# Two rows of every edge tile fetched by SyncE, and an expert stage outside a block

## The chip, the cores and the metric

The kernel runs on one core of a Trainium2 chip. The core has five engines with an instruction stream of their own: TensorE (PE) multiplies matrices, VectorE (DVE) and ScalarE (ACT) work elementwise, GpSimd (POOL) here mostly issues indirect transfers, and SyncE (SP) issues plain transfers and waits. They meet only through semaphores. Transfers from every engine run on the same 16 DMA engines. The metric is the device time of one execution in microseconds (us).

## What is computed

A graph layer and then a mixture of experts, on 3125 nodes of 256 features, 50000 edges (sorted by target node), 8 edge types and 8 experts of width 1024, all in float32:

```
# graph layer on xn = layernorm(x)
sums, cnt = segment sums of xn[src], 1 by (dst, type)
mean = sums / max(cnt, 1)
x1 = x + relu(sum over types r: mean[:, r] @ W[r] + xn @ W_root + bias)
# experts on z = layernorm(x1), normalised once more inside
p = softmax(z @ Wr + br); two best experts, weights made to sum to 1
h = gelu((zn * ln_g[e] + ln_b[e]) @ W1[e] + b1[e])
out = x1 + sum over the two experts: weight * (h @ W2[e] + b2[e])
```

## The kernel before

It runs in four stages. Each is a `with nc.Block()`, in which every engine has a body of its own, and at whose exit all engines meet at a barrier: every engine executes a DRAIN, then they exchange semaphores. GpSimd's DRAIN waits until its transfers are done with.

1. Projection (block at L231). The product of a node with a type's matrix is taken before the sum over edges: for 25 tiles of 128 nodes TensorE computes xn @ W[r] for all eight types, and SyncE stores the results to `y_table` in main memory, one row of 256 floats (1 KB) for each (node, type). Beside it VectorE works out the tables for the edges: `row_idx` holds, for edge number p of tile t, the row of `y_table` that it needs (partition p, column t; `keep_rows`, L569), and further tables say which blocks of 128 nodes a tile of 128 edges touches and with which weight 1 / cnt.
2. Gather (block at L771, from some 159 to 652 us in the profile). The 50000 edges are 391 tiles of 128 (`ET`). GpSimd fetches one tile with one indirect transfer (L786): 128 rows of `y_table`, named by a column of `row_idx`, into slot (t + 1) % 32 of a ring `gathered` of 32 tiles. Tiles go in pairs (`UNIT = 2`). Before a pair GpSimd waits until the ring has room, that is until `summed` has reached t + 2 - 32 + 24 (the number of 24 covers the tiles that span more than one block). SyncE waits for a pair's gathers by `rows_in` and adds to `tiles_in` (L777). TensorE goes through 415 (tile, block) pairs (`PAIRS`): it waits for `hots_weighed`, for the tile by `tiles_in`, and for a free result bank, and multiplies a weighted one-hot of the targets (`hot_w`, made by VectorE at L851 six pairs ahead, in a ring of `HOTS` buffers) with the gathered rows (L841). VectorE adds the result to the block's rows of `acc` (L865). TensorE reads the tiles' numbers eight at a time into registers (L819) and prepares them with register operations (L838, L841). In the same stage ScalarE loads the experts' weights in 64 pieces (L800) and rounds them to float16, VectorE takes the rest, and TensorE adds the root product in its first 50 pairs.
3. Router (block at L953): the residual, the second layer norm, the two best experts of each node, and the slots in which each expert's nodes stand.
4. Experts (block at L1258, 56 tiles). GpSimd gathers a tile's nodes (L1272), TensorE computes both products (L1347, L1358, L1360), ScalarE the gelu, and GpSimd scatters the weighted result with addition into `out` (L1284). SyncE only waits for all scatters, `y_added`, at the end. After the block the program is over.

The order of the work is written out by hand: each engine's body is a list of instructions, unrolled, and what an engine does next is what stands next in its body. Transfers issued by SyncE go through SyncE's own queue, in the order of its body.

Of the kernel before, what the change touches and what calls it, by code (L numbers as in the profile page):

```python
# [30 lines left out]
P = 128  # L31
F32, F16 = mybir.dt.float32, mybir.dt.float16
# [5 lines left out]
ds = bass.ds  # L38
# [16 lines left out]
def build(nc, a, out):  # L55
# [24 lines left out]
    with ExitStack() as whole:  # L80
# [44 lines left out]
        RING = 32  # L125

# [8 lines left out]
        with ExitStack() as s2:  # L135
# [61 lines left out]
            p_edge = ps("p_edge", s2)  # L197

# [32 lines left out]
            with nc.Block() as block:  # L231
                @block.sync
                def _(sp):
# [42 lines left out]
                    for t in range(NT - 1):  # L276
# [9 lines left out]
                        if t == 1:  # L286
                            load_x(3)
                        if t == 7:
                            sp.dma_start(wroot32[:], a["L0_gnn_W_root"].rearrange("(c k) o -> k c o", k=P)
                                         ).then_inc(wg_loaded[NY], 16)  # L290
# [180 lines left out]
                def _(dve):  # L471
# [96 lines left out]

                    def keep_tiles():  # L569
                        dve.wait_ge(tile_made, 1)  # L570
                        V.tensor_scalar(tile_need[:], p_edge[:, 0:PW], 1.0, None, ALU.add).then_inc(tile_kept, 1)
# [82 lines left out]
                    for t in range(NT):  # L654
# [44 lines left out]
                        if t == 14:  # L699
                            weight_lo(NY)  # L700
                        if t == 15:
                            keep_carried()
                            add_carried(ahead, 0, at_first)
# [27 lines left out]
        with ExitStack() as s3:  # L731
            UNIT, HOTS, SUMS = 2, 8, 4
# [16 lines left out]
            rows_in = [sem(f"edge_rows_in{u}") for u in range(UNITS)]  # L749
            hots_weighed, summed, added = sem("hots_weighed"), sem("summed"), sem("added")  # L750
# [20 lines left out]
            with nc.Block() as block:  # L771
                @block.sync
                def _(sp):
                    for t in range(0, ET, UNIT):
                        n = min(UNIT, ET - t)
                        sp.wait_ge(rows_in[t // UNIT % UNITS], 16 * (UNIT * (t // RING) + n))
                        sp.sem_inc(tiles_in, n)  # L777

                @block.gpsimd
                def _(pool):  # L780
                    for t in range(ET):
                        if t % UNIT == 0 and t + UNIT > RING:
# [4 lines left out]
                            out=gathered[:, (t + 1) % RING, :], out_offset=None, in_=y_table[:, :],  # L787
                            in_offset=bass.IndirectOffsetOnAxis(ap=row_idx[:, t:t + 1], axis=0),
# [115 lines left out]
        with ExitStack() as s4:  # L904
# [33 lines left out]
            used, token = arr("used", [ST]), arr("token", [ST])  # L938
            unused = arr("unused", [ST])
# [275 lines left out]
        with ExitStack() as s5:  # L1215
# [42 lines left out]
            with nc.Block() as block:  # L1258
                @block.sync
                def _(sp):  # L1260
                    sp.wait_ge(y_added[0], 16 * (ST // 2))
                    sp.wait_ge(y_added[1], 16 * (ST // 2))

                @block.gpsimd
                def _(pool):
                    def gather(s, half, par):
                        if exists(s):
                            if s >= 2:
                                pool.wait_ge(turned, s - 1)
                                pool.wait_ge(gate_kept, s - 1)  # L1270
                                pool.sem_inc(issue_clear)
                            pool.indirect_dma_start(  # L1272
                                out=rows[:, par, :], out_offset=None, in_=xn_table[:, :],
                                in_offset=bass.IndirectOffsetOnAxis(ap=slot_read[:, s:s + 1], axis=0),
                            ).then_inc(rows_in[par], 16)

                    def add_out(s, half, par):

                        if exists(s):
                            pool.wait_ge(y_ready, s + 1)  # L1280
                            if not (isinstance(s, int) and s == 0):
                                pool.wait_ge(y_added[1 - par], 16 * (half + par))
                            pool.sem_inc(issue_clear)
                            pool.indirect_dma_start(  # L1284
                                out=out[:, :], out_offset=bass.IndirectOffsetOnAxis(ap=slot_add[:, s:s + 1], axis=0),
                                in_=y[:, par, :], in_offset=None, compute_op=ALU.add,
                            ).then_inc(y_added[par], 16)

                    gather(0, 0, 0)
                    gather(1, 0, 1)  # L1290
                    for s in range(ST):
                        gather(s + 2, s // 2 + 1, s % 2)
                        add_out(s - 2, s // 2 - 1, s % 2)
                    add_out(ST - 2, (ST - 2) // 2, (ST - 2) % 2)
                    add_out(ST - 1, (ST - 1) // 2, (ST - 1) % 2)

                @block.scalar
                def _(act):
                    def x_hi(s, par):
                        if exists(s):  # L1300
                            act.wait_ge(xe_made, KC * s + KC)
                            nc.scalar.activation(xe_h[:, par, :, :], xe[:], ACT.Copy).then_inc(xe_hi, 1)  # L1302

                    def tick(s, par, expert):
                        for k in range(2):
                            act.wait_ge(hidden_made, 2 * s + (k + 1))
                            wait_from_first(act, h_ready, 2 * s - (1 - k))
                            for q in range(HALF):
                                ins = nc.scalar.activation(  # L1309
                                    h32[:, k, q * P:(q + 1) * P], p_h[k][:, q * P:(q + 1) * P], ACT.Gelu,  # L1310
                                    bias=params[:, ds(expert * HC + (B10 + k * HALF + q), 1)], scale=1.0 / W_SCALE)
                            ins.then_inc(gelu_done, 1)
                            if k == 0:
                                x_hi(s + 1, 1 - par)
                                after = expert_at(act, packs, s + 1)
                            act.wait_ge(gelu_done, 2 * s + (k + 1))
                            wait_from_first(act, y_made, s - 1)
                            nc.scalar.activation(h_h[:, par, k * HALF * P:(k + 1) * HALF * P], h32[:, k, :], ACT.Copy).then_inc(h_hi, 1)  # L1318
                        return after

                    act.wait_ge(packs_ready, 1)
                    packs = packs_of(ENG.Activation)
                    expert = expert_at(act, packs, 0)
                    x_hi(0, 0)
                    for s in range(ST):
                        expert = tick(s, s % 2, expert)

                @block.tensor
                def _(pe):
                    def turn(s, half, par):  # L1330
                        if exists(s):
                            pe.wait_ge(rows_in[par], 16 * half + 16)
                            for c in range(KC):
                                mm = pe.transpose(p_x[:, c * P:(c + 1) * P], rows[:, par, c * P:(c + 1) * P], ident[:])  # L1334
                            mm.then_inc(turned, 1)

                    def up(s, par, expert, hc):

                        k, q = divmod(hc, HALF)
                        if hc == 0:  # L1340
                            wait_from_first(pe, gelu_done, 2 * s - 1)
                        if hc == HALF:
                            wait_from_first(pe, h_ready, 2 * s)
                        for c in range(KC):
                            at = ds(expert * (KC * H) + (c * H + hc * P), P)
                            for n, (wp, xp) in enumerate(((w1h_f, xe_h), (w1h_f, xe_l), (w1l_f, xe_h))):
                                mm = pe.matmul(p_h[k][:, q * P:(q + 1) * P], wp[:, at], xp[:, par, c, :],  # L1347
                                               start=(c + n == 0), stop=(c == KC - 1 and n == 2))
                        if q == HALF - 1:
                            mm.then_inc(hidden_made, 1)  # L1350

                    def down(s, par, expert, hc):

                        if hc == 0:
                            pe.wait_ge(h_ready, 2 * s + 1)
                            wait_from_first(pe, y_part, s - 1)
                        at = expert * (HC * 2 * D) + hc * 2 * D
                        pe.matmul(p_y[par][:, 0:2 * D], h_h[:, par, hc * P:(hc + 1) * P], w2_f[:, ds(at, 2 * D)],  # L1358
                                  start=(hc == 0), stop=False)
                        mm = pe.matmul(p_y[par][:, 0:D], h_l[:, par, hc * P:(hc + 1) * P], w2_f[:, ds(at, D)],  # L1360
                                       start=False, stop=(hc == HC - 1))
                        if hc == HC - 1:
                            mm.then_inc(y_made, 1)
# [109 lines left out]
```

## Time and profile before

| | us |
|---|---|
| median of 3 runs | 1057.52 (1056.64 to 1058.94) |
| the profiled execution | 1058.57 |
| its span, first to last instruction | 1056.8 |
| projection / gather / router / experts | 158.6 / 492.7 / 60.6 / 339.6 |

The stages are windows of the span: 0 to 158.6, 159.4 to 652.1, 656.6 to 717.2, and 717.2 to the end. A row of instructions in the profile reads: line, engine, operation, what it writes and reads, how often. PEld is TensorE's weight loading, and a q behind an engine's name (SPq, POOLq) means an instruction that its sequencer handles itself, such as a wait, a register operation or the issue of a transfer. "idle before" is the time in which the engine stood before an instruction, and behind the arrow is what ended it; "issue" means that nothing that the profile shows was waited for.

### The profile page before, as it was taken

What the parts mean: (1) busy time and instruction counts of PE and PEld (TensorE: products, weight loads), DVE (VectorE), ACT (ScalarE), POOL (GpSimd) and SP (SyncE); (2) the same over time, 40 slices, a digit from 0 to 9 for tenths busy, and PEclk for the clock granted to TensorE, in tenths of its full rate; (3) what the DMA queues carried; (4) which work ended last, traced back from release to release, by engine and by line L of the source; (5) the groups of instructions that cost most, each with busy time, mean ns of one, the idle gap of its engine ahead of it and who ended that gap; (6) DMA issues with size and microseconds to landing.
All of it is one profiled execution on the core that took longest, in us unless ns stands there. A gap on an engine that the chain in (4) does not pass through costs nothing. (4 is left out here: it accounts for less than half of the span.)

```text
span 1056.8 us, 21350 instructions
## 1 busy us (share of the span) xinstructions
PE 842.4 (80%) x5571; PEld 568.2 (54%) x5571; DVE 693.8 (66%) x1825; ACT 396.2 (37%) x988; POOL 534.5 (51%) x560
## 2 busy tenths in 40 slices
PE   5999986766676666667666676926999999999995
PEld 2444444443444343444434344915777777777773
DVE  4886836776666666667666666785666666666663
ACT  4444431112112221122210000654666666666663
POOL 2200007777777777777777776002444444444442
PEclk9999998986766767776777767556999999999998
DMA  7754454455545555454544333830322332323331
GB/s 230 269 194 180 181 192 135 145 145 143 156 145 145 154 150 147 144 154 145 154 134 131 105 105 101 271 97 27 54 47 48 53 48 48 53 44 51 53 47 22
DMA packets 71835, 128.15 MB, mean 121 GB/s; under 512 B 14262, under 2 KB 46798, under 8 KB 71598
## 3 DMA queue, kind: packets, MB, share of 16 engines
q0 software_dynamic: 29520, 66.19, 26.1%
q1 hardware_dynamic: 27534, 42.96, 11.6%
q10 hardware_dynamic: 14672, 17.63, 5.5%
q8 instruction: 58, 0.95, 0.4%
q14 instruction: 51, 0.42, 0.1%
HBM read 86.80 MB, written 39.94 MB: 120 GB/s over the span
## 5 line engine op out<-in xcount | busy, mean ns | idle before, releaser
L786 POOL DMA_INDIRECT gathered<-y_table,pair_table x391 | 373.8, 956 | 245.3 <-POOLq L231 126.5
L841 PE MATMUL p_sum<-gathered,hot_w 128*128 x830 | 323.6, 541 | 154.6 <-SPq L777 149.1
L841 PEld LDWEIGHTS p_sum<-gathered,hot_w 128*128 128x128 f32 x830 | 198.3, 264 | 276.3 <-issue 247.3
L865 DVE TENSOR_TENSOR acc<-p_sum,acc 128x256 f32 x415 | 176.0, 424 | 168.6 <-PE p_sum L841 162.2
L1347 PE MATMUL p_h<-xe_h,w1h 128*128 128x128 f16 x896 | 176.5, 221 | 2.3 <-DVE xe_l L1405 2.3
L1347 PE MATMUL p_h<-xe_l,w1h 128*128 128x128 f16 x896 | 176.3, 221 | 0.0
L1347 PE MATMUL p_h<-xe_h,w1l 128*128 128x128 f16 x896 | 176.2, 221 | 0.0
L1358 PE MATMUL p_y<-w,h_h 128*128 x448 | 169.9, 380 | 1.6 <-DVE h_l L1427 1.2
L1284 POOL DMA_INDIRECT out<-y,slot_add x56 | 88.6, 1582 | 160.3 <-PE p_x L1334 138.5
L1309 ACT ACTIVATE h<-p_h,params 128x128 f32<-128x128 f32 x448 | 128.3, 368 | 108.3 <-PE p_h L1347 108.3
L851 DVE TENSOR_SCALAR hot_w<-iota_row,pair_table 128x128 f32<-128x128 f32 x415 | 151.6, 366 | 2.8 <-PEq L231 2.8
L350 PE MATMUL p_y<-wgh,w1h 128*128 128x512 f16 x400 | 126.5, 384 | 1.4 <-DVE w1h L504 1.4
L1360 PE MATMUL p_y<-w,h_l 128*128 x448 | 122.1, 273 | 0.0
L1347 PEld LDWEIGHTS p_h<-xe_h,w1h 128*128 x896 | 88.3, 99 | 51.8 <-issue 7.7
L1272 POOL DMA_INDIRECT rows<-xn_table,slot_read x56 | 55.8, 996 | 85.0 <-POOLq L953 57.8
L1427 DVE TENSOR_TENSOR h_l<-h,h_h 128x512 f16<-128x512 f32 x112 | 77.5, 692 | 21.4 <-ACT h_h L1318 16.3
L1347 PEld LDWEIGHTS p_h<-xe_l,w1h 128*128 x896 | 88.6, 99 | 4.8
L1347 PEld LDWEIGHTS p_h<-xe_h,w1l 128*128 x896 | 88.4, 99 | 0.2
L808 ACT ACTIVATE w<-x_first 128x512 f16<-128x512 f32 x32 | 20.1, 630 | 165.0 <-DVE w L869 157.7
L350 PE MATMUL p_y<-wgl,w1h 128*128 128x512 f16 x200 | 76.8, 384 | 0.0
L1405 DVE TENSOR_TENSOR xe_l<-xe,xe_h 128x256 f16<-128x256 f32 x56 | 23.8, 426 | 77.6 <-ACT xe_h L1302 77.6
L808 ACT ACTIVATE w1h<-x_first 128x512 f16<-128x512 f32 x32 | 20.1, 630 | 145.3 <-DVE w1l L869 137.5
(239 smaller groups left out, 937.8 us busy)
## 6 DMA issues: line engine op xcount, KB each, us to landing
y_table<-ystage SPq DMA_DIRECT2D x48, 512.0 KB, 2.6
x_first<-in_L_ffn_W ACTq DMA_DIRECT2D x64, 256.0 KB, 3.0
gathered<-y_table,pair_table POOLq DMA_INDIRECT x391, 2.8
out<-acc SPq DMA_DIRECT2D x5, 640.0 KB
xn_table<-xn SPq DMA_DIRECT2D x5, 640.0 KB, 4.2
wg<-in_L_gnn_W SPq DMA_DIRECT2D x8, 256.0 KB, 6.3
x_in<-in_x SPq DMA_DIRECT2D x3, 640.0 KB, 5.3
w1h<-in_x SPq DMA_DIRECT2D x1, 1280.0 KB
```

Of the source, the lines that this page charges most:

```text
L350: mm = pe.matmul(o, xt[:, t, xp, c * P:(c + 1) * P], wp[:, c, piece(q)], start=(n == 0), stop=(n == len(terms) - 1))
L786: pool.indirect_dma_start(out=gathered[:, (t + 1) % RING, :], out_offset=None, in_=y_table[:, :], in_offset=bass.IndirectOffsetOnAxis(ap=r ...
L841: pe.matmul(p_sum[p % SUMS][:, 0:D], hot_w[:, p % HOTS, :], gathered[:, ds(need[p % UNROLL] % RING, 1), :].rearrange("p a d -> p (a d)"), ...
L851: V.tensor_scalar(hot_w[:, p % HOTS, :], iota_row[:], dst_rel[:, p:p + 1], weight[:, p:p + 1], ALU.is_equal, ALU.mult).then_inc(hots_weigh ...
L865: V.tensor_tensor(here, p_sum[p % SUMS][:, 0:D], here, ALU.add).then_inc(added, 1)
L1272: pool.indirect_dma_start(out=rows[:, par, :], out_offset=None, in_=xn_table[:, :], in_offset=bass.IndirectOffsetOnAxis(ap=slot_read[:, s: ...
L1284: pool.indirect_dma_start(out=out[:, :], out_offset=bass.IndirectOffsetOnAxis(ap=slot_add[:, s:s + 1], axis=0), in_=y[:, par, :], in_offse ...
L1309: ins = nc.scalar.activation(h32[:, k, q * P:(q + 1) * P], p_h[k][:, q * P:(q + 1) * P], ACT.Gelu, bias=params[:, ds(expert * HC + (B10 + ...
L1347: mm = pe.matmul(p_h[k][:, q * P:(q + 1) * P], wp[:, at], xp[:, par, c, :], start=(c + n == 0), stop=(c == KC - 1 and n == 2))
L1358: pe.matmul(p_y[par][:, 0:2 * D], h_h[:, par, hc * P:(hc + 1) * P], w2_f[:, ds(at, 2 * D)], start=(hc == 0), stop=False)
L1360: mm = pe.matmul(p_y[par][:, 0:D], h_l[:, par, hc * P:(hc + 1) * P], w2_f[:, ds(at, D)], start=False, stop=(hc == HC - 1))
L1427: V.tensor_tensor(h_l[:, par, at], h32[:, k, :], h_h[:, par, at], ALU.subtract).then_inc(h_ready, 1)
```

## The change

Two rows of every tile, those of partitions 126 and 127, are no longer part of GpSimd's gather, which becomes one of 126 rows. SyncE fetches them, each with a plain transfer whose source row comes from a register. For this, the indices of these two rows are moved to one partition in the projection stage and packed, two to a word, by VectorE; SyncE loads eight words at a time into registers, splits each and issues two transfers per tile, and announces a pair of tiles, four tiles behind its own issue, once both the gathers and the single rows have landed. The ring of one-hots has seven buffers instead of eight, and three small arrays of the router share the new array's memory. The expert stage's five bodies become plain functions, called one after another for the five engines after the router's block, so that no block and no exit barrier surround them; their text is the same.

```diff
+        SIDE, SIDE_LEAD, LOADED = 2, 4, 8
+        side_area = sb("side_area", [P, ET], F32)
+        side_idx = side_area[0:1, :].bitcast(I32)
...
+            side_raw = sb("side_raw", [1, SIDE, ET], I32, s2)
...
+                        if t == 5:
+                            sp.wait_ge(row_kept, 1)
+                            sp.dma_start(side_raw[0:1, :, :], row_idx[P - SIDE:P, 0:ET].bitcast(I32)).then_inc(side_moved, 16)
...
+                    def pack_side():
+                        dve.wait_ge(side_moved, 16)
+                        V.scalar_tensor_tensor(side_idx, side_raw[:, 0, :], 16, side_raw[:, 1, :],
+                                               ALU.logical_shift_left, ALU.bitwise_or).then_inc(side_kept, 1)
...
                         if t == 14:
                             weight_lo(NY)
+                            pack_side()
...
-            UNIT, HOTS, SUMS = 2, 8, 4
+            UNIT, HOTS, SUMS = 2, 7, 4
...
+            SIDE_SEMS = 4
+            side_in = [sem(f"side_rows_in{u}") for u in range(SIDE_SEMS)]
...
-                    for t in range(0, ET, UNIT):
-                        n = min(UNIT, ET - t)
-                        sp.wait_ge(rows_in[t // UNIT % UNITS], 16 * (UNIT * (t // RING) + n))
-                        sp.sem_inc(tiles_in, n)
+                    def indices_of(t):
+                        n = min(LOADED, ET - t)
+                        return nc.values_load_multi_w_load_instructions(
+                            side_idx[0:1, t:t + n], engines=(ENG.SP,), min_val=0, max_val=(N * R << 16) + N * R,
+                            skip_runtime_bounds_check_because="two rows of the table")[1]
+
+                    def side_rows(t):
+                        if t + UNIT > RING and t % UNIT == 0:
+                            sp.wait_ge(summed, t + UNIT - RING + NT - 1)
+                        sp.reg_alu(side_at[0], packs[t % LOADED], 16, ALU.arith_shift_right)
+                        sp.reg_alu(side_at[1], packs[t % LOADED], 0xFFFF, ALU.bitwise_and)
+                        for k in range(SIDE):
+                            row = sp.snap(side_at[k], min_val=0, max_val=y_table.shape[0] - 1)
+                            sp.dma_start(gathered[P - SIDE + k:P - SIDE + k + 1, (t + 1) % RING, :],
+                                         y_table[ds(row, 1), :]).then_inc(side_in[t // UNIT % SIDE_SEMS], 16)
+
+                    side_at = [sp.alloc_register(f"side_at{k}") for k in range(SIDE)]
+                    sp.wait_ge(side_kept, 1)
+                    for t in range(0, ET + SIDE_LEAD + UNIT, UNIT):
+                        if t < ET:
+                            if t % LOADED == 0:
+                                packs = indices_of(t)
+                            for u in range(t, min(t + UNIT, ET)):
+                                side_rows(u)
+                        due = t - SIDE_LEAD
+                        if 0 <= due < ET:
+                            n = min(UNIT, ET - due)
+                            sp.wait_ge(rows_in[due // UNIT % UNITS], 16 * (UNIT * (due // RING) + n))
+                            sp.wait_ge(side_in[due // UNIT % SIDE_SEMS], 16 * SIDE * (UNIT * (due // (UNIT * SIDE_SEMS)) + n))
+                            sp.sem_inc(tiles_in, n)
...
                         pool.indirect_dma_start(
-                            out=gathered[:, (t + 1) % RING, :], out_offset=None, in_=y_table[:, :],
-                            in_offset=bass.IndirectOffsetOnAxis(ap=row_idx[:, t:t + 1], axis=0),
+                            out=gathered[0:P - SIDE, (t + 1) % RING, :], out_offset=None, in_=y_table[:, :],
+                            in_offset=bass.IndirectOffsetOnAxis(ap=row_idx[0:P - SIDE, t:t + 1], axis=0),
                         ).then_inc(rows_in[t // UNIT % UNITS], 16)
...
-            used, token = arr("used", [ST]), arr("token", [ST])
-            unused = arr("unused", [ST])
+            used, token, unused = (side_area[:, n * ST:(n + 1) * ST] for n in range(3))
...
-            with nc.Block() as block:
-                @block.sync
-                def _(sp):
-                    sp.wait_ge(y_added[0], 16 * (ST // 2))
-                    sp.wait_ge(y_added[1], 16 * (ST // 2))
+            def expert_stage_sync(sp):
+                sp.wait_ge(y_added[0], 16 * (ST // 2))
+                sp.wait_ge(y_added[1], 16 * (ST // 2))
...
+            expert_stage_sync(nc.sync)
+            expert_stage_gpsimd(nc.gpsimd)
+            expert_stage_scalar(nc.scalar)
+            expert_stage_tensor(nc.tensor)
+            expert_stage_vector(nc.vector)
```

## Rows read from the trace of the kernel before

**Rows 1.** The page: span; busy us, share of the span, instructions.

```profile
span 1056.8 us, 21350 instructions
...
PE 842.4 (80%) x5571; PEld 568.2 (54%) x5571; DVE 693.8 (66%) x1825; ACT 396.2 (37%) x988; POOL 534.5 (51%) x560
...
POOL 2200007777777777777777776002444444444442
...
```

**Rows 2.** Busy us by stage, instructions; then clock, DMA share, GB/s.

```profile
...
0.00:158.60 158.60, 143.82 (x689) 69.20 (x689) 105.15 (x235) 69.65 (x135) 13.42 (x47) 1.00 0.57 208
159.40:652.10 492.70, 338.95 (x974) 211.98 (x974) 324.88 (x913) 78.78 (x128) 373.80 (x391) 0.75 0.48 140
...
717.20:1056.80 339.60, 320.22 (x3696) 251.79 (x3696) 211.71 (x515) 209.86 (x616) 144.38 (x112) 0.97 0.29 46
...
```

**Rows 3.** The gather's line: ns min/median/max, first and last start; landing.

```profile
...
L786 POOL DMA_INDIRECT gathered<-y_table,pair_table x391: 949/953/1192, 159.5 to 651.1; - x196
...
DMA to landing us min/median/max: 2.7/2.8/5.6
```

**Rows 4.** Timeline of GpSimd, 299 to 304 us: start, duration, idle before.

```profile
...
300.86 0.96 POOL L786 DMA_INDIRECT gathered<-y_table,pair_table  x1 [0.30 <-issue]
302.12 0.96 POOL L786 DMA_INDIRECT gathered<-y_table,pair_table  x1 [0.30 <-issue]
...
```

**Rows 5.** Waits of the whole span: us in total, times, longest.

```profile
...
PE p_sum L841 <- SPq L777: 149.1, 138, 4.0
...
POOL gathered L786 <- issue: 97.8, 321, 0.3
...
POOL gathered L786 <- PE p_sum L841: 21.0, 69, 0.3
...
```

**Rows 6.** Waits of SyncE, same columns.

```profile
...
SPq L777 <- DMA gathered<-y_table,pair_table: 488.9, 196, 5.2
...
```

**Rows 7.** The expert block's exit, by its line: ns min/median/max, start.

```profile
...
L1258 POOLq DRAIN  x1: 8461/8461/8461, 1048.1 to 1048.1; - x1
L1258 SPq COMPARE_BRANCH  x1: 33/33/33, 1052.1 to 1052.1; - x1
...
L1258 SPq EVENT_SEMAPHORE  x1: 17/17/17, 1056.8 to 1056.8; - x1
...
```

**Rows 8.** Timeline of GpSimd at the end.

```profile
...
1048.35 1.55 POOL L1284 DMA_INDIRECT out<-y,slot_add  x1 [2.97 <-DMA out<-y,slot_add]
```

**Rows 9.** Timeline of SyncE, one-row copies; then larger transfers by line.

```profile
24.32 0.25 SPq L247 DMA_DIRECT2D run_dst_i<-in_dst  x1
...
24.61 0.79 SPq L246 DMA_DIRECT2D run_typ_i<-in_edge_type  x2
...
L281 SPq DMA_DIRECT2D y_table<-ystage x48: 319/320/375, 17.5 to 150.9; - x48
...
L289 SPq DMA_DIRECT2D wroot<-in_L_gnn_W_root x1: 436/436/436, 60.3 to 60.3; - x1
...
L800 ACTq DMA_DIRECT2D x_first<-in_L_ffn_W x64: 334/364/492, 158.7 to 541.1; - x64
...
```

**Rows 10.** Register operations and loads of TensorE in the gather stage.

```profile
L838 PEldq ALU_OP  x415: 32/33/42, 159.6 to 653.3; - x139
...
L841 PEldq FUSED_REGOPS  x415: 79/81/103, 163.9 to 654.1; - x139
...
L819 PEldq TENSOR_LOAD <-pair_table x52: 587/592/779, 158.7 to 647.9; - x52
...
```

**Rows 11.** Software queue, 160 to 650 us: packets, MB, share of engines.

```profile
...
q0 software_dynamic: 18624, 50.88, 36.3%
...
```

**Rows 12.** The scatter with addition, by its line.

```profile
...
L1284 POOL DMA_INDIRECT out<-y,slot_add x56: 1547/1582/1652, 738.2 to 1048.4; - x56
...
```

**Rows 13.** Timeline of VectorE in the projection stage, 98 to 104 us.

```profile
...
99.67 0.68 DVE L499 SCALAR_TENSOR_TENSOR w1h<-wroot,w1h 128x512 f16<-128x512 f32 x1
102.84 0.42 DVE L504 TENSOR_TENSOR w1h<-p_turn,w1h 128x256 f16<-128x256 f32 x1 [2.49 <-ACT w1h L429]
```

More of the change, by code:

```diff
@@ L125, in build @@
         RING = 32
+        SIDE, SIDE_LEAD, LOADED = 2, 4, 8
+        side_area = sb("side_area", [P, ET], F32)
+        side_idx = side_area[0:1, :].bitcast(I32)
+        side_moved, side_kept = sem("side_moved"), sem("side_kept")
         w1h = sb("w1h", [P, KC * NX, H], F16)
@@ new lines, in expert_stage_sync, with expert_stage_gpsimd, gather, add_out @@
+            def expert_stage_sync(sp):
+                sp.wait_ge(y_added[0], 16 * (ST // 2))
+                sp.wait_ge(y_added[1], 16 * (ST // 2))
+            def expert_stage_gpsimd(pool):
+                def gather(s, half, par):
+                    if exists(s):
+                        if s >= 2:
+                            pool.wait_ge(turned, s - 1)
+                            pool.wait_ge(gate_kept, s - 1)
+                            pool.sem_inc(issue_clear)
+                        pool.indirect_dma_start(
+                            out=rows[:, par, :], out_offset=None, in_=xn_table[:, :],
+                            in_offset=bass.IndirectOffsetOnAxis(ap=slot_read[:, s:s + 1], axis=0),
+                        ).then_inc(rows_in[par], 16)
+                def add_out(s, half, par):
+                    if exists(s):
+                        pool.wait_ge(y_ready, s + 1)
+                        if not (isinstance(s, int) and s == 0):
+                            pool.wait_ge(y_added[1 - par], 16 * (half + par))
+                        pool.sem_inc(issue_clear)
+                        pool.indirect_dma_start(
+                            out=out[:, :], out_offset=bass.IndirectOffsetOnAxis(ap=slot_add[:, s:s + 1], axis=0),
+                            in_=y[:, par, :], in_offset=None, compute_op=ALU.add,
+                        ).then_inc(y_added[par], 16)
+                gather(0, 0, 0)
+                gather(1, 0, 1)
+                for s in range(ST):
+                    gather(s + 2, s // 2 + 1, s % 2)
+                    add_out(s - 2, s // 2 - 1, s % 2)
+                add_out(ST - 2, (ST - 2) // 2, (ST - 2) % 2)
+                add_out(ST - 1, (ST - 1) // 2, (ST - 1) % 2)
@@ new lines, in expert_stage_scalar, with x_hi, tick @@
+            def expert_stage_scalar(act):
+                def x_hi(s, par):
+                    if exists(s):
+                        act.wait_ge(xe_made, KC * s + KC)
+                        nc.scalar.activation(xe_h[:, par, :, :], xe[:], ACT.Copy).then_inc(xe_hi, 1)
+                def tick(s, par, expert):
+                    for k in range(2):
+                        act.wait_ge(hidden_made, 2 * s + (k + 1))
+                        wait_from_first(act, h_ready, 2 * s - (1 - k))
+                        for q in range(HALF):
+                            ins = nc.scalar.activation(
+                                h32[:, k, q * P:(q + 1) * P], p_h[k][:, q * P:(q + 1) * P], ACT.Gelu,
+                                bias=params[:, ds(expert * HC + (B10 + k * HALF + q), 1)], scale=1.0 / W_SCALE)
+                        ins.then_inc(gelu_done, 1)
+                        if k == 0:
+                            x_hi(s + 1, 1 - par)
+                            after = expert_at(act, packs, s + 1)
+                        act.wait_ge(gelu_done, 2 * s + (k + 1))
+                        wait_from_first(act, y_made, s - 1)
+                        nc.scalar.activation(h_h[:, par, k * HALF * P:(k + 1) * HALF * P], h32[:, k, :], ACT.Copy).then_inc(h_hi, 1)
+                    return after
+                act.wait_ge(packs_ready, 1)
+                packs = packs_of(ENG.Activation)
+                expert = expert_at(act, packs, 0)
+                x_hi(0, 0)
+                for s in range(ST):
+                    expert = tick(s, s % 2, expert)
@@ new lines, in expert_stage_tensor, with turn, up, down @@
+            def expert_stage_tensor(pe):
+                def turn(s, half, par):
+                    if exists(s):
+                        pe.wait_ge(rows_in[par], 16 * half + 16)
+                        for c in range(KC):
+                            mm = pe.transpose(p_x[:, c * P:(c + 1) * P], rows[:, par, c * P:(c + 1) * P], ident[:])
+                        mm.then_inc(turned, 1)
+                def up(s, par, expert, hc):
+                    k, q = divmod(hc, HALF)
+                    if hc == 0:
+                        wait_from_first(pe, gelu_done, 2 * s - 1)
+                    if hc == HALF:
+                        wait_from_first(pe, h_ready, 2 * s)
+                    for c in range(KC):
+                        at = ds(expert * (KC * H) + (c * H + hc * P), P)
+                        for n, (wp, xp) in enumerate(((w1h_f, xe_h), (w1h_f, xe_l), (w1l_f, xe_h))):
+                            mm = pe.matmul(p_h[k][:, q * P:(q + 1) * P], wp[:, at], xp[:, par, c, :],
+                                           start=(c + n == 0), stop=(c == KC - 1 and n == 2))
+                    if q == HALF - 1:
+                        mm.then_inc(hidden_made, 1)
+                def down(s, par, expert, hc):
+                    if hc == 0:
+                        pe.wait_ge(h_ready, 2 * s + 1)
+                        wait_from_first(pe, y_part, s - 1)
+                    at = expert * (HC * 2 * D) + hc * 2 * D
+                    pe.matmul(p_y[par][:, 0:2 * D], h_h[:, par, hc * P:(hc + 1) * P], w2_f[:, ds(at, 2 * D)],
+                              start=(hc == 0), stop=False)
+                    mm = pe.matmul(p_y[par][:, 0:D], h_l[:, par, hc * P:(hc + 1) * P], w2_f[:, ds(at, D)],
+                                   start=False, stop=(hc == HC - 1))
+                    if hc == HC - 1:
+                        mm.then_inc(y_made, 1)
+                def tick(s, half, par, before, expert):
+                    pe.wait_ge(xe_ready, s + 1)
+                    for hc in range(HC):
+                        if hc == HALF // 2:
+                            turn(s + 1, half + par, 1 - par)
+                        up(s, par, expert, hc)
+                        if hc == HC - 3:
+                            after = expert_at(pe, packs, s + 1)
+                        if exists(s - 1):
+                            down(s - 1, 1 - par, before, hc)
+                    return after
+                pe.wait_ge(packs_ready, 1)
+                packs = packs_of(ENG.PE)
+                before, expert = None, expert_at(pe, packs, 0)
+                turn(0, 0, 0)
+                for s in range(ST):
+                    after = tick(s, s // 2, s % 2, before, expert)
+                    before, expert = expert, after
+                for hc in range(HC):
+                    if hc == HALF:
+                        pe.wait_ge(h_ready, 2 * ST)
+                    down(ST - 1, (ST - 1) % 2, before, hc)
```

227 lines of the change are left out of this document (59 added, 168 removed).

## The prediction

> **What bounds the kernel now.** I read the busy table of the page first, then the busy times by stage, then the gather's own line, and last the waits. The page says that no engine is full over the whole span: TensorE 80%, GpSimd 51% [rows 1]. By stage it is different [rows 2]. Projection (0 to 158.6 us): TensorE busy 143.82 of 158.60. Experts (717.2 to the end): TensorE 320.22 of 339.60. Router, 60.6 us, mixed. The gather stage, 159.4 to 652.1, is the only one in which TensorE has room (338.95 of 492.70), and VectorE too (324.88). GpSimd is busy 373.80 there, which looks like room as well, but it isn't: the timeline of GpSimd shows one gather of 0.96 us every 1.26 us, always with 0.30 us between two [rows 4]. The gather's line gives 391 instructions with a median of 953 ns [rows 3], and with the 0.305 us of an average gap (97.8 / 321 [rows 5]) 391 x (0.953 + 0.305) = 491.9 us is the stage. The waits agree: GpSimd waited for the ring 69 times, never over 0.3 us, so not beyond its usual gap, while TensorE waited 149.1 us for SyncE's announcement [rows 5], which itself waited 488.9 us for gathers to land [rows 6]. So GpSimd's issue sets the gather stage, and everything else follows it.
>
> The second place is the end. The last scatter starts at 1048.35 [rows 8]; SyncE passes its two waits for the scatters at 1052.1 (its branch out of the block), and yet the barrier opens at 1056.8: GpSimd's DRAIN, 8.461 us from 1048.1, ends at 1056.56 [rows 7]. Nothing is computed in these 4.6 us.
>
> **The expert stage without a block.** What goes is the exit of that block: the five drains and the semaphore round. Bodies and their order stay. The end becomes SyncE's last wait, 1052.1 plus a semaphore instruction of 17 ns, against 1056.8: **-4.6 us**. What is late next is the scatter's landing, so no more is to be had. The bounds: 0, if the drain is only moved behind the last instruction, where the profiled execution has 1058.57 - 1056.8 = 1.8 us, and -4.7, all of it. I take the drain as gone, since nothing that remains asks for it. The barrier that opens the stage is the exit of the router's block and stays.
>
> **The gather with 126 rows.** The trace has only 128-row gathers, so I bound. From below in cost: if all 953 ns go by rows, two rows are 14.9 ns, over 391 gathers -5.8 us. Above: 0, if it is all fixed. To choose: the scatter with addition handles as many rows and takes 1582 ns against 953 [rows 12], 629 ns more for what an added read per row costs, 629 / 128 = 4.9 ns a row. That is my estimate of one row's work: 2 x 4.9 x 391 = **-3.8 us**. The 0.305 us of issue between gathers I leave as it is.
>
> What the gather's split over the DMA engines says: in 160 to 650 us the software queue moved 18624 packets for 390 gathers [rows 11], 47.8 each, which is 3 on each of 16 engines. The Trainium skill (DMA: Bandwidth & Descriptors, section "Why a DMA increments its semaphore by 16 and not by 1") says that the engine count is the largest one up to 16 that divides the slowest dimension, which is 14 for 126 rows, with nine rows each instead of eight. The trace agrees with it for 128 rows; no run here shows it for 126. By that rule the sum would not be -3.8 but that of one of the two rivals on an uneven split below.
>
> **SyncE's new work.** This is the step that decides the sign, since SyncE must now serve a pair of tiles in the time in which GpSimd issues two gathers, 2 x 1.258 = 2.515 us, and its program is serial: wait for the ring, four row transfers, wait for gathers and rows, announce. The trace has no transfer with a register address, and none in which SyncE loads registers, so I add from the nearest rows. A transfer of one row: 0.25 us and 0.04 to the next, from the short copies of the projection stage [rows 9]. Its register operations: 81 ns for the address, as TensorE needs for its ring slot, and 33 ns for the copy into a value [rows 10]. So 4 x (0.25 + 0.04 + 0.081 + 0.033) = 1.62. Splitting the packed index: 4 x 33 ns = 0.13. One load of eight indices per four pairs: 592 / 4 = 0.15. Four semaphore instructions of 17 ns [rows 7]: 0.07. Sum 1.96 us, under 2.515 with 0.55 to spare; with 0.14 more per transfer it is used up, at an issue of 0.39 us. The neighbours lie on both sides: a store of 128 partitions on SyncE 0.320, ScalarE's weight loads 0.364 (2.42 us a pair, still under), the root weights 0.436 (2.71, over) [rows 9]. I take 1.96, since the one-row copies have the shape of the new ones; both ends are kept for the range. So SyncE's part is hidden behind GpSimd: **0**.
>
> The new waits. Behind SyncE's wait for the ring stand its own four transfers and the announcement of the pair four tiles back, and TensorE waits for that. It is the condition that GpSimd waits for too, and GpSimd was never held by it. How late may an announcement be? A pair is announced some 1.26 + 2.8 = 4.1 us after its first gather starts [rows 3, 4]; TensorE has 338.95 / 391 x 2 = 1.7 us of work per pair [rows 2]; GpSimd needs the result eight tiles later at the earliest, 10.1 us. So 4 us of lateness are free, about two rounds of SyncE. The first announcement needs 0.59 + 12 x 0.40 + 12 x 0.033 = 5.8 us from 158.6, so 164.4 against 163.9 (TensorE's first [rows 10]); up to tile 31 GpSimd doesn't wait for the ring at all, so that is covered. The side rows have four tiles, 5 us, to land. The few bytes (2 KB a tile) meet DMA engines at a share of 0.48 [rows 2]: nothing.
>
> **Small edits.** Seven buffers of one-hots instead of eight: the one-hot six pairs ahead now needs pair p done, and VectorE has just waited for that pair's sum before it, so nothing. The packing of the indices on VectorE is one instruction of at most 0.7 us behind the root weights' second half at 99.67, and VectorE idles 2.49 us there [rows 13]: covered by TensorE's products; without cover 0.7 us. The small copy on SyncE in the projection stage waits for row indices made two tiles earlier; SyncE's stores behind it move by some 0.3 us and nobody waits for them so soon.
>
> **The sum**, for the profiled execution: 1058.57 - 4.6 - 3.8 = 1050.2. It lies 1.05 us above the median 1057.52 of the runs, so the forecast against the median is **1049.1 us**.
>
> **Rivals.**
> - SyncE becomes the bound (slower). Place: its round per pair of tiles; it decides from an issue of 0.39 us per row transfer. Price at the 0.436 row: 2.71 - 2.515 = 0.19 us on 195.5 pairs = +38, less 4.6 at the end: 1091 us; each further 0.05 us of issue adds 39. For it: register addresses may cost more than the sum of their parts, there are sixteen instructions in a round, and I counted no gap between them but the transfers' own. Against: one-row copies at 0.25 and a reserve of 0.55.
> - A ninth row per engine (slower). 126 rows can't be shared out evenly over 16 engines; the largest even split below that is 14 engines with nine rows each, where now 16 have eight. If GpSimd's time goes by rows per engine, a ninth row costs 953 / 8 = 119 ns at most, +46.6 us; by the scatter's added part, 629 / 8 = 79 ns, +30.7. Less 4.6: 1084 to 1099. For it: the three packets per engine show that the work is laid out by engine. (It is where the page's rule above leads.) Against: 4.9 ns a row suits work done row by row.
> - The same split, but the time goes by engines (much faster): two engines fewer, 2 / 16 of 953 = 119 ns less, -46.6 - 4.6: 1006 us. GpSimd would then issue every 1.14 us, and SyncE, at 0.98 per tile, stay just ahead. Nothing in the trace speaks for it beyond the packets.
> - The change doesn't do what it says: the gather's cost is fixed and the drain moves behind the last instruction. 1057.5 us, no change.
>
> **How the numbers follow.** Forecast 0.55, with its own range of 1046 to 1054 (the bounds 0 and -5.8 of the gather, a little late announcing). SyncE as the bound 0.20, the ninth row 0.12, the cheaper gather 0.07, no effect 0.06. To leave no more than 2 in 10 out, the range goes down to 1040 and up to 1080, which takes in SyncE at up to some 2.65 us a pair and the milder half of a dearer gather. A difference of less than 0.2%, 2.1 us, can't be told from none. Faster: the forecast and the cheap gather less a small tail, 0.60; same 0.09; slower 0.31.
>
> **What would show it.** The gather's line: its median against 953 ns (I expect about 943) and its gap against 0.30. If the gap stays 0.30 and GpSimd's waits for the ring stay at 0.3 us each, SyncE isn't the bound; if GpSimd waits for TensorE's sums with more than that, and TensorE for SyncE while the gathers have long landed, it is. SyncE's row transfers should read 0.25 to 0.32 us. At the end no DRAIN stands behind the last landing, and the span closes about 3.7 us after the last scatter starts. The forecast is wrong if the stage is longer than 492 us, or if a drain or wait of GpSimd's still follows the last scatter.

## The result and the profile after

The changed kernel takes 1064.78 us (median of 4 runs, 1064.69 to 1065.99) where the kernel before, with a fourth run added to the three above, takes 1058.23: the ratio of the runs is 1.0067, with an interval of 1.0052 to 1.0082. The forecast was 1049.1 and faster; it is slower, by 6.6 us between the medians. The profiled execution took 1065.99 us, its span is 1064.8 against 1056.8.

By stage, each from one barrier to the next: projection 158.8 us (158.6 before), gather 511.1 (498.2), router 60.4 (60.4), experts 334.5 (339.6). So 12.9 us were lost in the gather stage and 5.1 won in the last. (The table of the kernel before gives 492.7 for the gather stage because it counts from the first gather's start to the last one's end.) The busy times by stage answer to [rows 2]: from the first gather's start to the last one's end it is 506.30 us now, and TensorE and VectorE are busy there for nearly as long as before (343.18 us against 338.95, and 322.75 against 324.88).

```profile
...
0.00:158.80 158.80, 143.80 (x689) 69.06 (x689) 105.64 (x236) 69.65 (x135) 13.43 (x47) 1.00 0.56 208
159.80:666.10 506.30, 343.18 (x974) 206.28 (x974) 322.75 (x913) 78.77 (x128) 387.10 (x391) 0.75 0.48 137
...
730.20:1064.80 334.60, 318.88 (x3696) 251.17 (x3696) 211.91 (x515) 209.74 (x616) 144.37 (x112) 0.98 0.29 47
...
```

The gather's line answers to [rows 3], the timeline of GpSimd to [rows 4]. There are fewer rows in a gather, and it takes longer: a median of 987 ns against 953, while the gap between two is still 0.30 us. 391 x 0.034 us = 13.3 us.

```profile
...
L828 POOL DMA_INDIRECT gathered<-y_table,pair_table x391: 982/987/1208, 159.8 to 665.1; - x196
...
DMA to landing us min/median/max: 2.8/2.9/4.4
```

```profile
...
299.94 0.99 POOL L828 DMA_INDIRECT gathered<-y_table,pair_table  x1 [0.30 <-issue]
301.23 0.99 POOL L828 DMA_INDIRECT gathered<-y_table,pair_table  x1 [0.31 <-PE p_sum L883]
...
```

The waits answer to [rows 5] and [rows 6]: GpSimd waits for TensorE's sums no longer than its usual gap, 0.3 us at most. SyncE still waits for gathers, 63.7 us in 86 of its 196 rounds (a round is its work for one pair of tiles); it isn't the bound, but most of its former waiting (488.9 us) is gone.

```profile
...
PE p_sum L883 <- SPq L819: 156.8, 145, 5.2
...
POOL gathered L828 <- PE p_sum L883: 18.0, 59, 0.3
...
```

```profile
...
SPq L819 <- DMA gathered<-y_table,pair_table: 63.7, 86, 2.6
...
SPq L799 <- PE p_sum L883: 0.9, 4, 0.2
...
```

SyncE's own rows, by line, answer to [rows 9] and [rows 10]: the copy into a value 29 ns, the transfer of one row 225 ns, the load of eight indices 692 ns.

```profile
...
L803 SPq MOVE gathered<-y_table x782: 29/29/39, 160.0 to 662.4; - x196
L803 SPq DMA_DIRECT2D gathered<-y_table x782: 224/225/335, 160.1 to 662.5; - x196
...
```

```profile
...
L792 SPq TENSOR_LOAD <-side_area x49: 683/692/1118, 158.9 to 654.4; - x49
...
```

The end answers to [rows 7] and [rows 8]. The last scatter starts at 1060.90; SyncE's wait for it, now the last instruction of the program, is over at 1064.7. No drain follows.

```profile
...
1060.90 1.55 POOL L1322 DMA_INDIRECT out<-y,slot_add  x1 [2.96 <-DMA out<-y,slot_add]
```

```profile
...
L1301 SPq EVENT_SEMAPHORE  x1: 28/28/28, 1064.7 to 1064.7; - x1
...
```

### The profile page after: what moved, and what is told of

The parts are those of the page before. It is cut to its first block and busy times, and to the rows that moved or that the text cites. A ratio compares the mean times of both kernels' runs of the same rounds, so it can differ in the third digit from the quotient of the medians.

```text
span 1064.8 us, 24519 instructions
## 1 busy us (share of the span) xinstructions
PE 844.9 (79%) x5571; PEld 561.5 (53%) x5571; DVE 692.4 (65%) x1826; ACT 395.8 (37%) x988; POOL 547.8 (51%) x560
## 5 line engine op out<-in xcount | busy, mean ns | idle before, releaser
L828 POOL DMA_INDIRECT gathered<-y_table,pair_table x391 | 387.1, 990 | 245.8 <-issue 227.7
L883 PE MATMUL p_sum<-gathered,hot_w 128*128 x830 | 327.5, 538 | 164.3 <-SPq L819 156.8
L883 PEld LDWEIGHTS p_sum<-gathered,hot_w 128*128 128x128 f32 x830 | 192.7, 258 | 295.6 <-issue 269.7
L893 DVE TENSOR_SCALAR hot_w<-iota_row,pair_table 128x128 f32<-128x128 f32 x415 | 148.6, 359 | 2.7 <-PEq L236 2.7
```

The source lines that it names most:

```text
L828: pool.indirect_dma_start(out=gathered[0:P - SIDE, (t + 1) % RING, :], out_offset=None, in_=y_table[:, :], in_offset=bass.IndirectOffsetOn ...
L883: pe.matmul(p_sum[p % SUMS][:, 0:D], hot_w[:, p % HOTS, :], gathered[:, ds(need[p % UNROLL] % RING, 1), :].rearrange("p a d -> p (a d)"), ...
L893: V.tensor_scalar(hot_w[:, p % HOTS, :], iota_row[:], dst_rel[:, p:p + 1], weight[:, p:p + 1], ALU.is_equal, ALU.mult).then_inc(hots_weigh ...
```

## The experiments

Two theories stood after this result. A: the shape is what costs, 126 rows can't be shared out over the DMA engines as 128 can. B: SyncE's 782 transfers get in the way of GpSimd's work, and the shape is free.

**One part alone: 126 rows, nothing for SyncE.** The other two rows of a tile are left out.

```diff
-  out=gathered[:, (t + 1) % RING, :], ... ap=row_idx[:, t:t + 1]
+  out=gathered[0:126, (t + 1) % RING, :], ... ap=row_idx[0:126, t:t + 1]
-  pe.matmul(..., hot_w[:, p % HOTS, :], gathered[:, ds(...), :], ...)
+  pe.matmul(..., hot_w[0:126, p % HOTS, :], gathered[0:126, ds(...), :], ...)
```

> The kernel before with one edit: the gather takes 126 rows and nobody fetches the other two (those edges are left out; TensorE multiplies over 126 partitions). No new work on SyncE, all blocks kept. If the shape of 126 rows is what costs, the gather reads 987 ns as in the changed kernel, 34 ns more than 953, and the run takes 391 x 0.034 = 13.3 us more than before, about 1071 us. If it is SyncE's transfers that slow GpSimd down, the gather reads 953 or a little less here and the run takes 1054 to 1058 us.

1070.69 us, a ratio of 1.0120 (1.0104 to 1.0135). The gather's line in this kernel:

```profile
...
L786 POOL DMA_INDIRECT gathered<-y_table,pair_table x391: 986/990/1212, 158.5 to 664.7; - x196
...
```

990 ns without any transfer of SyncE's. That is what theory A says.

**The other part alone: SyncE's transfers, beside a gather of 128 rows.**

```diff
-  sp.dma_start(gathered[P - SIDE + k:P - SIDE + k + 1, (t + 1) % RING, :], ...
+  sp.dma_start(side_area[P - 12 + t % 6 * SIDE + k:P - 11 + t % 6 * SIDE + k, 0:D], ...
-  out=gathered[0:P - SIDE, (t + 1) % RING, :], ... ap=row_idx[0:P - SIDE, t:t + 1]
+  out=gathered[:, (t + 1) % RING, :], ... ap=row_idx[:, t:t + 1]
```

> The changed kernel, but the gather takes all 128 rows again, and SyncE's 782 row transfers go to spare memory that nobody reads. If the shape of 126 rows is what costs: gather 953 ns, and the time of before less the 4.6 us of the expert block, about 1053.6 us. If SyncE's transfers slow GpSimd: gather about 987 ns and about 1065 us.

1053.18 us, a ratio of 0.9954 (0.9939 to 0.9970). Its gather's line:

```profile
...
L828 POOL DMA_INDIRECT gathered<-y_table,pair_table x391: 952/957/1195, 159.2 to 652.0; - x196
...
```

957 ns, 4 more than before, with all of the new work on SyncE. Even these 4 aren't shown to be SyncE's: a kernel further down in which SyncE issues no transfer in this stage (gather_nodrain_2) has the same median.

```profile
...
L786 POOL DMA_INDIRECT gathered<-y_table,pair_table x391: 950/957/1195, 158.2 to 650.5; - x196
...
```

And beside the next kernel, which has no such transfers either, the runs overlap (1052.62 to 1053.90 here, 1051.98 to 1053.59 there). So B explains nothing that stands clear of the scatter; the 34 ns are the shape's.

**The expert stage without its block, and nothing else** (the kernel before with the last hunk of the diff).

> The kernel before with the expert stage alone taken out of its block. Both theories: gather 953 ns; the span ends when the last scatter has landed, 3.8 us after it starts instead of 8.4, so 4.6 us less than before, about 1053.6 us. If GpSimd's drain is only moved behind the last instruction: a span 4.6 us shorter, but the same 1058 us.

1052.39 us, 0.9952 (0.9939 to 0.9966); in a second set of runs, on another chip, 1052.59 and 0.9948 (0.9934 to 0.9961). The last scatter, in its timeline, and the span:

```profile
...
1046.82 1.55 POOL L1281 DMA_INDIRECT out<-y,slot_add  x1 [3.01 <-DMA out<-y,slot_add]
```

```profile
span 1050.7 us, 21338 instructions
...
```

3.9 us from its start to the end of the span, as forecast. The runs, not only the span, are 5.5 us shorter, so the drain isn't paid behind the last instruction. On the contrary: between the end of the span and the time of the execution there are 1.3 us here (1051.98 and 1050.7) where there were 1.8 (1058.57 and 1056.8), and the prediction hadn't counted on these 0.5 us.

**How GpSimd's time goes by the number of rows.** The same edit as in the first experiment, with other numbers.

> As rows126, with 112 rows, which 16 engines share evenly at seven rows each (16 edges of each tile are left out). If GpSimd's time goes by rows per engine at the 34 ns that the ninth row cost: 953 - 34 = 919 ns, about 1045 us. If it goes row by row at the predicted 4.9 ns: 953 - 78 = 875 ns, about 1028 us. If it is fixed but for uneven splits: 953 ns, 1058 us.

> As rows126 with 120 rows (8 edges of each tile left out). Theory A, engines are the largest count up to 16 that divides the rows evenly, and GpSimd's time goes by rows per engine: 15 engines with eight rows, so 953 ns as with 128, and 3 packets for each engine. Theory B, any count that is no multiple of 16 pays a fixed remainder of about 37 ns: 990 ns, as with 126.

> As rows126 with 124 rows (4 edges of each tile left out). Theory A: 4 engines with 31 rows each, 23 more than eight, at 30 to 37 ns each 953 + 690 to 850 = 1640 to 1800 ns, and a run of some 1325 to 1390 us. Theory B: 990 ns, 1071 us.

> As rows126 with 64 rows, four for each of 16 engines (half of the edges left out). Both theories: 953 - 4 x 28 to 37 = 805 to 841 ns, if a row per engine is worth the same all the way down, and a run near 1000 to 1014 us; row by row at 4.9 ns it would be 953 - 314 = 639 ns, and GpSimd would no longer be the bound.

> As rows126 with 127 rows, a prime number (one edge of each tile is left out). If the split is the largest even one up to 16, one engine takes all 127 rows: at the 14.3 ns per row of depth between 8 rows (953 ns) and 31 (1282 ns, 124 rows on 4 engines) 953 + 119 x 14.3 = 2650 ns, with 33 packets per engine in the counts and a landing of far over 4.6 us; a run of some 1720 us. If a prime falls back to an uneven split over 16 engines: 950 to 1000 ns and about 1060 us.

The gather's line of these kernels, in the order 112, 120, 124, 64, 127, one fence each; for 124 and 127 the landing too:

```profile
...
L786 POOL DMA_INDIRECT gathered<-y_table,pair_table x391: 918/925/1165, 158.5 to 638.7; - x196
...
```

```profile
...
L786 POOL DMA_INDIRECT gathered<-y_table,pair_table x391: 972/973/1215, 159.7 to 659.8; - x196
...
```

```profile
...
L786 POOL DMA_INDIRECT gathered<-y_table,pair_table x391: 1277/1282/1624, 159.9 to 779.4; - x196
...
DMA to landing us min/median/max: 4.0/4.6/6.6
```

```profile
...
L786 POOL DMA_INDIRECT gathered<-y_table,pair_table x391: 894/902/1127, 158.3 to 650.4; - x196
...
```

```profile
...
L786 POOL DMA_INDIRECT gathered<-y_table,pair_table x391: 2534/2541/2885, 159.0 to 1269.2; - x196
...
DMA to landing us min/median/max: 7.8/10.0/13.4
```

The times, of one run each, were 1049.28, 1066.85, 1187.69, 1060.67 and 1683.39 us. In a table, with the even split that the rule of the largest divisor gives, and the software queue's packets for one gather. For these I took 391 x 48 from the page's 29520 of the kernel before, which leaves 10752 for the other 112 transfers, the same in every kernel here, and divided the rest of each kernel's count by 391:

| rows | engines x rows | GpSimd, ns | packets a gather | packets / 16 |
|---|---|---|---|---|
| 64 | 16 x 4 | 902 | 32 | 2 |
| 112 | 16 x 7 | 925 | 48 | 3 |
| 128 | 16 x 8 | 953 | 48 | 3 |
| 120 | 15 x 8 | 973 | 48 | 3 |
| 126 (SyncE unchanged) | 14 x 9 | 990 | 64 | 4 |
| 124 | 4 x 31 | 1282 | 144 | 9 |
| 127 | 1 x 127 | 2541 | 528 | 33 |

The counts, from the pages of the kernels with 126, 124 and 127 rows:

```profile
...
q0 software_dynamic: 35776, 65.42, 26.1%
...
```

```profile
...
q0 software_dynamic: 67056, 65.17, 25.6%
...
```

```profile
...
q0 software_dynamic: 217200, 68.77, 23.6%
...
```

The last column is one packet for every four rows that the fullest engine has, rounded up, and one more: 31 rows give 8 + 1, 127 give 32 + 1. The time from issue to landing fits 124 rows on four engines and 127 on one: 4.6 and 10.0 us against 2.8.

That the counts are sixteen times the last column, although so few engines carry rows, is explained by the small packets. The pages of the kernels before and with 126, 124 and 127 rows, in this order:

```profile
...
DMA packets 71835, 128.15 MB, mean 121 GB/s; under 512 B 14262, under 2 KB 46798, under 8 KB 71598
...
```

```profile
...
DMA packets 78091, 127.38 MB, mean 119 GB/s; under 512 B 16608, under 2 KB 54618, under 8 KB 77854
...
```

```profile
...
DMA packets 109371, 127.13 MB, mean 107 GB/s; under 512 B 51798, under 2 KB 84334, under 8 KB 109134
...
```

```profile
...
DMA packets 259515, 130.73 MB, mean 78 GB/s; under 512 B 201942, under 2 KB 234478, under 8 KB 259278
...
```

Under 512 B there are 2346, 37536 and 187680 more than before, which is 6, 96 and 480 a gather: 2 engines x 3 packets, 12 x 8 and 15 x 32. In the traces these packets carry 4 bytes where a row of 1024 would stand (127 rows: for each of the 15 engines 31 packets of 16 bytes and one of 12), while the engines with rows have up to four rows, 4096 bytes, in a packet. So an engine without rows gets as many packets as the fullest one, nearly empty, and the split over 14, 4 and 1 engines can be read off directly. The Trainium skill's rule (DMA: Bandwidth & Descriptors, section "Why a DMA increments its semaphore by 16 and not by 1"), the largest count up to 16 that divides the rows, names 127 as a case for one engine; the runs agree with it in all seven.

GpSimd's time goes with the depth, the rows of the fullest engine, at much the same rate all along: (2541 - 1282) / 96 = 13.1 ns a row from 31 to 127, (1282 - 973) / 23 = 13.4 from 8 (120 rows) to 31, and (953 - 902) / 4 = 12.8 from 4 to 8. So most of the time is fixed, and half the rows cost 95% of it. I had expected 28 to 37 ns a row, from single steps: that made 64 rows too cheap (805 to 841 ns) and 124 far too dear (1640 to 1800). The kernel with 112 rows fits worst, 28 ns under 128 for one row less in each engine.

And 120 rows, as deep as 128 but on 15 engines, met neither expectation (953 or 990): they cost 20 ns more, and why is not shown. Both add up for 126: 953 + 20 + 13 = 986, where 987 and 990 were measured; that is a fit and no test of its own. Theory "B" of the runs with 120 and 124 rows, a fixed 37 ns for every count that is no multiple of 16, is out by the 1282. One more reading stands untested, that GpSimd doesn't work longer but waits for the DMA engines; against it speaks that the shortest gather of each kernel lies within 8 ns of its median (2534 and 2541 for 127 rows).

The kernel with 64 rows has its own surprise. GpSimd issues every 1.2 us there, and yet its gathers take from 158.3 to 651.3 us, as long as before. The busy times in the window of the kernel before, and GpSimd's wait for the ring:

```profile
...
159.40:652.10 492.70, 437.56 (x971) 262.98 (x970) 327.73 (x909) 78.77 (x128) 352.37 (x391) 0.50 0.31 88
...
```

```profile
...
POOL gathered L786 <- PE p_sum L841: 44.8, 79, 9.2
...
```

The gathers and their usual gaps come to 391 x (0.902 + 0.305) = 472 us; some 21 of GpSimd's 44.8 us of waiting for TensorE's sums come on top. TensorE is busy for 437.56 us instead of 338.95 [rows 2], at a mean granted clock of 0.50, the lower of its two levels (1.2 GHz), against 0.75. What lowers it was not tried; so in this kernel TensorE's sums took back what the cheaper gather would have won.

**How far SyncE is from being the bound.** side_only with a third transfer per tile (`for k in range(3)`).

> side_only with a third row transfer per tile (a copy of the first, to spare memory). In the changed kernel a round of SyncE takes 2.0 us plus a quarter of a 0.69 us index load, 2.17 us per pair of tiles, with transfers 0.42 us apart. If SyncE's reserve is what these rows say, 2.17 + 0.84 = 3.0 us per pair is over GpSimd's 2.52, SyncE becomes the bound, and the gather stage takes 196 x 3.0 = 590 us, 97 more: about 1150 us. If SyncE's rounds overlap with more than I think and it is nowhere near the bound: 1053 us as side_only.

1173.84 us, in one run. SyncE's announcements, by their line, and GpSimd's wait for the ring:

```profile
...
L819 SPq EVENT_SEMAPHORE  x196: 27/28/789, 167.1 to 771.5; - x196
...
```

```profile
...
POOL gathered L828 <- PE p_sum L883: 86.3, 84, 8.2
...
```

(771.5 - 167.1) / 195 = 3.10 us a pair, and GpSimd waits up to 8.2 us for TensorE's sums. SyncE itself waited for no gather there any more, and the gather's median is 955 ns, as good as unchanged. So a third row makes SyncE the bound, and two don't. The time is 24 us over the expectation: 3.10 instead of 3.0 a pair is 20 of them.

**A better exit for the gather stage too.** block_only, with `nc.Block(no_gpsimd_drain=True)` for the block of the gather stage.

> block_only, and in addition the gather stage's block closes without GpSimd's drain (the other engines still meet at its barrier). In the kernel before the barrier opens at 656.8 us, 0.1 after GpSimd's drain ends, while VectorE, the last of the others, is through at 655.5. So the router should start 1.1 to 1.3 us sooner, about 1051.2 us. If the drain is only paid at the next exit: the same as block_only, 1052.4 us.

> block_only again, beside gather_nodrain on the same chip: 1052.4 us.

> gather_nodrain again, beside block_only on the same chip: 0.5 to 1.2 us less than block_only if the drain at the gather stage's exit is saved, the same if it is paid later.

1051.93 us, 0.9940 (0.9926 to 0.9953), and beside block_only on the same chip 1052.08 (runs from 1051.45 to 1052.71) against 1052.59 (1051.92 to 1053.22). The stage's exit in the second run:

```profile
...
L771 DVEq EVENT_SEMAPHORE  x2: 21/21/21, 655.2 to 655.4; - x2
L771 POOLq EVENT_SEMAPHORE  x2: 17/17/17, 655.2 to 655.3; - x2
...
L771 DVEq DRAIN  x1: 448/448/448, 654.7 to 654.7; - x1
...
```

The barrier opens 0.25 us after VectorE's drain, where it opened 1.3 us after it before (656.8 and 655.1 + 0.43). But the two kernels' runs overlap: this gain is not shown by the times. Both are faster than the kernel before, by some 6 us, and than the changed one.

## Why the prediction was wrong

- **What bounds the kernel**: right. The span moved by what GpSimd's gathers and the end moved: 0.2 (projection) + 12.9 - 5.1 = 8.0 us.
- **The block**: right. Forecast -4.6; after the last scatter's start 3.9 us follow where 8.5 did. The stage is 5.1 shorter; the other 0.5 lies ahead of that scatter and isn't explained.
- **The gather with 126 rows**: the step that failed, and the sign of the whole with it. I wrote "-3.8 us", between "-5.8" and "0"; it was +34 ns a gather, +13.3 us, outside of both bounds. Two assumptions went wrong. I bounded by the number of rows alone, though the packets, three for each of 16 engines, showed a layout by engine. And I took 4.9 ns a row from the scatter with addition, while sixteen rows less, one in every engine (112 rows), are worth 28 ns in all, and taking rows off costs time when the split gets worse (120, 124, 126 and 127 rows). I called SyncE's round the step that decides the sign; this one did.
- **The rival of the ninth row** named the mechanism and its direction, with 0.12. Its price was too high (31 to 47 us against 13.3): I spread all 953 ns over the eight rows, and most of them are fixed, since four rows still take 902. The lower price came from the scatter's 79 ns a row, where the runs show some 13; and the 20 ns that fewer than 16 engines cost (120 rows) were in neither. The opposite rival, fewer engines and so a cheaper gather, has the sign wrong by these 20 ns.
- **The range**: 1064.78 lies within 1040 to 1080, and that is luck. Its upper end was set by SyncE at 2.65 us a pair; of the dearer gather it took in nothing, as that rival's own times, 1084 and 1099, both lie above it.
- **SyncE's new work**: right, nearly in size. A round without waiting takes 2.04 us in the trace (announcements at 404.25 and 406.29) and one with an index load 2.85 (to 409.14); one in four has a load, so 2.24 us where I had 1.96. The transfers are 225 ns and not 250, the load 692 and not 592; the gaps between instructions, which I didn't count, make up the rest. The first announcement came at 165.8 us and not at 164.4, without effect on GpSimd, whose waits for the ring stayed at 0.3 us.

```profile
...
L819 SPq EVENT_SEMAPHORE  x196: 27/28/28, 165.8 to 668.2; - x196
...
```

- **The small edits**: nothing that can be told, as forecast; the projection stage is 0.2 us longer, and between runs of kernels in which it is unchanged its end varies by more (157.4 us in gather_nodrain_2, 159.1 in gather_nodrain).
- **What was not in the sum**: the gather stage's exit hides 1.0 us of the loss. Before, the barrier opened 4.7 us after the last gather's end, and GpSimd's drain had ended last; now it is 3.8 us, and VectorE's drain ends last. Before, then after:

```profile
...
L771 POOLq DRAIN  x1: 19623/19623/19623, 637.0 to 637.0; - x1
...
L771 DVEq DRAIN  x1: 433/433/433, 655.1 to 655.1; - x1
L771 SPq EVENT_SEMAPHORE  x1: 17/17/17, 656.8 to 656.8; - x1
...
```

```profile
...
L787 POOLq DRAIN  x1: 17866/17866/17866, 651.6 to 651.6; - x1
...
L787 DVEq DRAIN  x1: 431/431/431, 669.3 to 669.3; - x1
L787 SPq EVENT_SEMAPHORE  x1: 17/17/17, 669.9 to 669.9; - x1
...
```

From the forecast's -8.4 us to the +8.0 of the span it is 16.4. The gathers make 17.4 of it: 506.3 - 492.7 = 13.6, of which 391 medians are 13.3, and the 3.8 that didn't come. Ahead of the first gather stand 0.4 more (159.8 against 159.4); off go 1.0 at the gather stage's exit and 0.5 in the last stage. That is 16.3, the rest rounding.

## What to carry to other kernels

The indirect transfer of these kernels is shared out over the DMA engines by divisors, in all seven row counts tried. Keep such a count a multiple of 16, and if rows are to be taken off it, take sixteen or none: one row less than 128 makes it 2.7 times as long for GpSimd (2541 against 953 ns). And where a step is priced by a proportion, first look for the unit in which the work is laid out; here the packet counts showed it ahead of the change. The exit of a last block can cost microseconds that nobody needs: look at what stands behind the last landing.

## What was unexpected of the hardware

Most of an indirect gather's time on GpSimd is fixed: 902 ns for 64 rows, 953 for 128. The rest goes with the rows of the fullest engine, some 13 ns each, even where few engines carry rows at all (1282 ns for four engines, 2541 for one). The engines without rows get as many packets as the fullest, of 4 bytes for a row (480 such packets a gather with 127 rows). Whether GpSimd's time goes by the depth or by the packets of all sixteen engines these runs can't tell, as the one is always sixteen times the other.
